# Stacking query and key terms on chip, with the projections one step later, in a fused attention and expert kernel

## The chip, the cores and the metric

One core of one Trainium2 chip runs the whole program. The metric is the device time of one execution in microseconds (us). A kernel is run several times on the chip and the median counts; the profile shows one further execution, and its span runs from the first to the last instruction.

## The reference

Sixteen sequences of 512 tokens with 256 channels pass through one pre-norm layer: banded attention with 16 heads of 16 channels, then a mixture of eight experts of which each token uses two. Cut to what matters:

```python
xa = layernorm(x)                                    # x is 16 x 512 x 256
q, k, v = heads(xa @ Wq + bq), heads(xa @ Wk + bk), heads(xa @ Wv + bv)
scores = einsum('bhqd,bhkd->bhqk', q, k) / sqrt(16)
scores = where(abs(i - j) <= half, scores, -1e30)    # half is at most 60, from the data
out = einsum('bhqk,bhkd->bhqd', softmax(scores), v)
x = x + per_head(out, W_o) @ Wfc + bfc
xm = layernorm(x)
gates = softmax(xm @ Wg + bg); top = the two largest
h = silu((xm @ W1[e] + b1[e]) * (xm @ W3[e] + b3[e]))
x = x + sum over top of gate * (h @ W2[e] + b2[e]) @ Wf + bf
```

Products of query, key and value projections and of scores are taken in half precision with every operand split into a high and a low part, so that a product is a sum of three terms.

## The kernel before, in words

The program has three stages: a setup that prepares weights, the attention stage (`build_attention`), and the experts (`build_experts`). The change lies in the attention stage alone.

The attention stage is written engine by engine. Each engine has its own instruction stream, in which a step `i` stands for one sequence and has 16 rounds `n` (line 872 on ScalarE, 1135 on VectorE, 1325 on TensorE). The order in a stream is the order in the code; semaphores hold the streams together. The steps run from -1 to 17. In a step the engines work on several sequences at once:

- `exps` and `score_for_exp`: the scores of sequence `i`, one window of 64 keys in each round, and their exponentials; `weigh_values` multiplies them with the values two rounds later.
- `score_for_max` and `row_max`: the same scores of the next sequence, three rounds ahead, of which VectorE (DVE) takes each row's maximum from `p_max`. `p_max` holds one round, so that TensorE (PE) may write round r only after `row_max` of round r - 1 (line 1254).
- In round 13 the maxima of sequence `i + 1` are transposed (`transpose_max`), scaled on ScalarE (ACT) into `m_rows` (`maxima`, line 811) and copied by SP's queue into one row of the stacked operand `qs` (`store_max`, line 606). `score_for_exp` of the next step's round 0 waits for these copies (line 1259).
- For sequence `i + 3`: the normalisation (`norm` on ACT, round 0), its transposes (`transposes("T", ...)`, rounds 2 and 3, with `transposed_hi` on ACT and `transposed_lo` on DVE), and the query and key projections (`project`, rounds 6, 9, 12 and 15; `scaled_qk` on ACT makes the value `qf` and its high part `qk_hi`, `split_qk` on GpSimd (POOL) the low part `qk_lo`). The value projections (`values`) of sequence `i + 1` stand in rounds 0 and 1.
- For sequences `i - 1` and `i - 2`: output projection, residual, second normalisation, gate and routing. POOL scatters a sequence's rows to the experts' regions (`scatter`, four indirect DMAs at a time).
- Every second step the weights of one expert are squared, scaled and split, by ACT (`squares`, `scaled_weights`) and POOL (`low_weights`). Even steps scale and split two of its three matrices at their end, odd steps the third.

A score's operand must hold three terms of a head in adjacent partitions: `qs` and `ks` have 128 partitions, of which each half holds 3 x 16 rows (high, low, high for queries; high, high, low for keys), and a 49th with the maxima in `qs`. Projections come out with another order of partitions, so SP moves them: `stage` (line 577) writes the six term pieces of the queries or keys into the DRAM tensor `qk_dram`, 128 KB in each DMA, and `stack` (line 586) reads them back in stacked order, 192 KB in each DMA. `gk` names the half of the heads: `gk` 0 is wanted in round 13 of the step before, `gk` 1 in round 5. Before the first step, `LEAD_BATCHES` = 2 sequences are projected, staged and stacked.

All projections, transposes and small products share the two banks of `p_sh`; `JOB_SLOTS` (line 94) lists which job stands in which round, and each job waits until the one two before it has been read out.

POOL's instructions of a step stand in the order of lines 731 to 763. `norm` there (line 668) makes the scale and shift of a normalisation; it holds one set of them, and waits until ACT has used up the last one:

```python
def norm(b):
    pool.wait_ge(s_mv1, b + 1)
    wait(pool, s_xn, b)
    rstd(var1, rs1)
```

Of the kernel before, what the change touches and what calls it, by code (L numbers as in the profile page):

```python
# [6 lines left out]
F16 = mybir.dt.float16  # L7
# [15 lines left out]
Q = 64  # L23
# [67 lines left out]
LEAD_BATCHES = 2  # L91
FIRST_STEP, LAST_STEP = -1, B + 1
PROMPT = B - 3
JOB_SLOTS = {0: ("V", 1, 0), 1: ("V", 1, 1), 2: ("T", 3, 0), 3: ("T", 3, 1), 4: ("D", -1, 0), 5: ("D", -1, 1), 6: ("QK", 3, 0),
             7: ("R", -2, 0), 9: ("QK", 3, 1), 10: ("G", -1, 0), 11: ("G", -1, 1), 12: ("QK", 3, 2), 13: ("M", 1, 0),
             14: ("G", -1, 2), 15: ("QK", 3, 3)}


def shared_bank_jobs():

    order = []
    for b in range(LEAD_BATCHES):
        order.extend(("T", b, c) for c in range(NC))
        order.extend(("QK", b, k) for k in range(4))
# [368 lines left out]
def build_attention(nc, io, keep):  # L473
    with ExitStack() as ctx:  # L474
# [85 lines left out]
        STACK_DMAS, STAGE_DMAS = 4, 6  # L560
        MROW_DMAS = 4
# [4 lines left out]
        def _(sp):  # L566
# [5 lines left out]
            def load_x(b):  # L572

                taken(sp, s_free, "D", b - HELD, 1)
                sp.dma_start(xt[b % HELD][:], io["x"][b].rearrange("(t p) d -> p t d", p=P)).then_inc(s_x[b % 2], 16)

            def stage(b, w):


                sp.wait_ge(s_qk, 4 * b + 2 * w + 2)  # L580
                for term, src in enumerate(((qk_hi, qk_lo, qk_hi), (qk_hi, qk_hi, qk_lo))[w]):
                    for e in range(2):
                        sp.dma_start(qk_dram[b % 2, w, :, e, term].rearrange("g p s -> p g s"),
                                     src[Q * e:Q * e + Q, 2 * w:2 * w + 2, :]).then_inc(s_stage[w], 16)

            def stack(b, gk, w):
# [1118 lines left out]
```

## Time and profile before

| | |
|---|---|
| median of 3 runs | 1511.99 us (1508.51 to 1519.24) |
| the profiled execution | 1513.79 us |
| its span, first to last instruction | 1512.0 us |
| mean granted TensorE clock | 0.892 of 2.4 GHz |
| busy: TensorE, weight loads | 1282.3 us (85%), 933.8 us (62%) |
| busy: VectorE, ScalarE, GpSimd | 964.1 us (64%), 798.6 us (53%), 648.4 us (43%) |
| mean busy share of the DMA engines by queue: SP and ACT's dynamic ones, POOL's | 31.2% and 5.9%, 13.1% |

Busy shares are means over the three stages, which have different limits. A row of the trace gives an instruction's start and its duration in us, its engine, its line, what it writes and reads, and in brackets the engine's idle time before it with what ended that. TensorE's matmuls overlap, so that a group's time there is from the first start to the last end.

### The profile page before, as it was taken

How to read it: one execution, taken by the hardware profiler on the slowest of the kernel's cores; microseconds unless marked ns; L12 is line 12 of the kernel's file. 1: busy time of each engine (PE TensorE's matmuls, PEld its weight loads, DVE VectorE, ACT ScalarE, POOL GpSimd, SP SyncE). 2: the span in 40 equal slices, each digit the busy share in tenths (PEclk: the TensorE clock that was granted, in tenths of full speed). 3: DMA queues.
4: the chain of work that ended last, by engine and by line, in shares of the span. 5: the costliest groups of instructions: out<-in, count | busy, mean ns of one | idle time of the engine just before them, and what ended most of it. 6: DMA issues, size and time to landing. Idle time of an engine off the chain costs nothing. (4 is left out here: it accounts for less than half of the span.)

```text
span 1512.0 us, 46360 instructions
## 1 busy us (share of the span) xinstructions
PE 1282.3 (85%) x18200; PEld 933.8 (62%) x18200; DVE 964.1 (64%) x2064; ACT 798.6 (53%) x1388; POOL 648.4 (43%) x682
## 2 busy tenths in 40 slices
PE   6667888998787878887888872699999999999996
PEld 5534455554454545544555442588888888888886
DVE  4224668677867686778657655366666666666664
ACT  1354756666456555664565530355555545555554
POOL 2031422535345435354552646154445544544454
PEclk9867998998888889988988765799999999999998
DMA  7465463554654544645454232446664484464543
GB/s 130 166 141 133 101 191 94 144 146 122 175 127 128 159 108 145 159 112 170 113 149 119 89 101 81 110 65 121 124 120 64 64 173 63 66 122 69 66 63 49
DMA packets 218473, 175.33 MB, mean 116 GB/s; under 512 B 126650, under 2 KB 190650, under 8 KB 218314
## 3 DMA queue, kind: packets, MB, share of 16 engines
q1 hardware_dynamic: 160906, 116.61, 31.2%
q0 software_dynamic: 25728, 33.78, 13.1%
q10 hardware_dynamic: 31680, 22.70, 5.9%
q8 instruction: 114, 1.87, 0.5%
q14 instruction: 45, 0.37, 0.1%
HBM read 66.32 MB, written 89.40 MB: 103 GB/s over the span
## 5 line engine op out<-in xcount | busy, mean ns | idle before, releaser
L973 DVE TENSOR_REDUCE mx<-p_max 128x4 f32<-128x736 f32 (+1 forms) x256 | 219.0, 856 | 186.0 <-PE p_max L1244 185.2
L807 ACT ACTIVATE probs<-p_exp,unscale 128x736 f32<-128x736 f32 (+1 forms) x256 | 210.4, 822 | 199.5 <-PE p_exp L1244 197.2
L1487 PE MATMUL p_h<-xt_parts,w_hi 128*128 128x256 f16 x1824 | 274.8, 273 | 3.1 <-DVE xt_parts L1575 3.1
L1579 DVE SCALAR_TENSOR_TENSOR t<-p_h,b,t 128x256 f32<-128x256 f32 x272 | 131.0, 483 | 162.9 <-ACT t L1526 159.2
L1624 POOL DMA_INDIRECT out<-yw,tokens x136 | 211.9, 1558 | 28.2 <-POOL tick L1623 18.3
L1623 POOL TENSOR_TENSOR tick<-tick 128x1 f32<-128x1 f32 x136 | 83.1, 611 | 270.2 <-ACT yw L1543 270.2
L1526 ACT ACTIVATE t<-p_h,b,undo 128x256 f32<-128x256 f32 x272 | 149.1, 559 | 93.8 <-PE p_h L1487 87.5
L1487 PEld LDWEIGHTS p_h<-xt_parts,w_hi 128*128 128x128 f16 x1824 | 178.7, 98 | 24.6 <-DVE t L1579 3.4
L1487 PE MATMUL p_h<-xt_parts,w_lo 128*128 128x256 f16 x912 | 174.5, 273 | 0.0
L1237 PE MATMUL p_max<-mask,ident_bf 64*64 64x368 bf16 (+1 forms) x1024 | 93.8, 356 | 86.6 <-DVE mx L973 85.0
L702 POOL DMA_INDIRECT routed<-rows,slots x128 | 129.5, 1012 | 47.6 <-issue 47.5
L1275 PE MATMUL p_out<-probs,v 64*32 64x184 f32 (+1 forms) x4096 | 147.9, 350 | 2.0 <-DVE out_t L983 2.0
L678 POOL TENSOR_TENSOR qk_lo<-qf,qk_hi 128x512 f16<-128x512 f32 x64 | 74.4, 1162 | 155.8 <-ACT qk_hi L791 155.5
L1237 PEld LDWEIGHTS p_max<-mask,ident_bf 64*64 64x64 bf16 x1024 | 30.1, 107 | 161.9 <-DVE mx L973 110.5
L1531 ACT ACTIVATE hf<-t 128x512 f32<-128x512 f32 x136 | 85.7, 630 | 78.0 <-DVE t L1579 78.0
L1499 PE MATMUL p_y<-w_hi,h_hi 128*128 128x256 f16 x456 | 124.3, 273 | 1.2 <-DVE y L1594 1.2
L1499 PE MATMUL p_y<-w_lo,h_hi 128*128 128x256 f16 x456 | 124.3, 273 | 0.0
L1499 PE MATMUL p_y<-w_hi,h_lo 128*128 128x256 f16 x456 | 124.3, 273 | 0.0
L666 POOL TENSOR_TENSOR rs<-var,neg_half 128x4 f32<-128x4 f32 x32 | 33.0, 1032 | 189.9 <-DVE var L937 111.9
L1237 PE MATMUL p_exp<-mask,ident_bf 64*64 64x368 bf16 (+1 forms) x1024 | 91.1, 346 | 22.2 <-ACT probs L807 21.9
L1588 DVE SCALAR_TENSOR_TENSOR h_lo<-hf,h_scale,h_hi 128x512 f16<-128x512 f32 x136 | 102.2, 751 | 10.1
L789 ACT ACTIVATE qf<-p_sh,qk_bias,unscale 128x512 f32<-128x512 f32 x64 | 49.8, 778 | 99.0 <-PE p_sh L1212 99.0
(240 smaller groups left out, 2704.4 us busy)
## 6 DMA issues: line engine op xcount, KB each, us to landing
qk_dram<-qk_hi SPq DMA_DIRECT2D x128, 128.0 KB, 2.9
qs<-qk_dram SPq DMA_DIRECT2D x64, 192.0 KB, 6.3
ks<-qk_dram SPq DMA_DIRECT2D x64, 192.0 KB, 7.5
x_in<-in_x SPq DMA_DIRECT2D x16, 512.0 KB, 4.6
qk_dram<-qk_lo SPq DMA_DIRECT2D x64, 128.0 KB, 2.8
w_mat<-in_W ACTq DMA_DIRECT2D x16, 512.0 KB, 5.7
out<-x_sb SPq DMA_DIRECT2D x16, 512.0 KB
w_split<-w_first_hi SPq DMA_DIRECT2D x8, 768.0 KB, 5.1
```

What stands on the lines that cost most here:

```text
L702: nc.gpsimd.indirect_dma_start(out=io["routed"], out_offset=bass.IndirectOffsetOnAxis(ap=slots[b % 3][:, j, t:t + 1], axis=0), in_=rows[b ...
L807: nc.scalar.activation(probs[r % 3][:, :, 0:hi - lo].rearrange("p (e s) w -> p e s w", e=2), p_exp[:, :, 0:2 * WIN].rearrange("p e (s w) - ...
L973: nc.vector.tensor_reduce(out=maxes, in_=p_max[:, :, 0:2 * WIN].rearrange("p e (s w) -> p e s w", s=2)[:, :, :, 0:hi - lo], axis=AX.X, op= ...
L1237: nc.tensor.matmul(out, keep["ident_bf"][Q * e:Q * e + Q, Q * e:Q * e + Q], keep["mask"][Q * e:Q * e + Q, None, off:off + hi - lo].to_broa ...
L1275: last = nc.tensor.matmul(p_out[32 * g:32 * g + 32, half, lo:hi], v[b % 3][rows_of, k, 4 * gk + g, :], probs[r % 3][rows_of, g, 0:hi - lo] ...
L1487: last = nc.tensor.matmul(p_h[:, m % KC, k, :], w[e][a][:, k, HID * c + P * m:HID * c + P * m + P], xt[:, x, c, :], start=(n == 0 and c == ...
L1499: last = nc.tensor.matmul(p_y[:, b, :], h[a][:, m, P * b:P * b + P], w[e][v][:, 2, D * m:D * m + D], start=(m == 0 and n == 0 and b % 2 == ...
L1526: nc.scalar.activation(t1[m][:], p_h[:, m % KC, 0, :], ACT.Identity, bias=kept["b13"][:, 0, e, m:m + 1], scale=kept["undo"][:, e:e + 1]).t ...
L1531: nc.scalar.activation(hf[q][:], t3[q][:], ACT.Silu).then_inc(s_silu, 1)
L1579: nc.vector.scalar_tensor_tensor(t3[m // 2][:, m % 2, :], p_h[:, m % KC, 1, :], kept["b13"][:, 1, e, m:m + 1], t1[m][:], ALU.add, ALU.mult ...
L1588: nc.vector.scalar_tensor_tensor(h[1][:, 2 * q:2 * q + 2, :], hf[q][:], kept["h_scale"][:, e:e + 1], h[0][:, 2 * q:2 * q + 2, :], ALU.mult ...
L1624: nc.gpsimd.indirect_dma_start(out=io["out"].rearrange("b s d -> (b s) d"), out_offset=bass.IndirectOffsetOnAxis(ap=tokens[:, b, :].bitcas ...
```

## The change

The DRAM tensor `qk_dram` and `stage` go. `stack` now copies from `qk_hi` and `qk_lo` straight into `qs` or `ks`, in six DMAs of 64 KB for each pair of `gk` and of query or key (16 partitions written, 64 read). A pair of the stacked operand now stands at `4 * gk + 2 * half + s` instead of `4 * half + 2 * gk + s`, so the maxima go in eight DMAs instead of four.

The projections of a sequence move from step `i + 3` to `i + 2`, and one sequence instead of two is projected ahead of the steps. The jobs get other rounds: transposes 0 and 1 (from 2 and 3), values 2 and 8 (from 0 and 1), projections 3, 6, 9 and 12 (from 6, 9, 12 and 15) in the order query half 0, key half 0, query half 1, key half 1. ACT's `norm` moves from round 0 to round 13, ahead of `maxima`. POOL and SP are put in order accordingly. Loads of `x`, the stores and the expert weights stay whole transfers.

```diff
-LEAD_BATCHES = 2
+LEAD_BATCHES = 1
...
-JOB_SLOTS = {0: ("V", 1, 0), 1: ("V", 1, 1), 2: ("T", 3, 0), 3: ("T", 3, 1), 4: ("D", -1, 0), 5: ("D", -1, 1), 6: ("QK", 3, 0),
...
+QK_ORDER = (0, 2, 1, 3)
+QK_SLOTS = (3, 6, 9, 12)
+JOB_SLOTS = {0: ("T", 2, 0), 1: ("T", 2, 1), 2: ("V", 1, 0), 3: ("QK", 2, 0), 4: ("D", -1, 0), 5: ("D", -1, 1), 6: ("QK", 2, 2),
...
@@ SP @@
-                for term, src in enumerate(((qk_hi, qk_lo, qk_hi), (qk_hi, qk_hi, qk_lo))[w]):
-                    for e in range(2):
-                        sp.dma_start(qk_dram[b % 2, w, :, e, term].rearrange("g p s -> p g s"),
-                                     src[Q * e:Q * e + Q, 2 * w:2 * w + 2, :]).then_inc(s_stage[w], 16)
...
+                sp.wait_ge(s_qk, 4 * b + 2 * gk + w + 1)
+                for term, src in enumerate(((qk_hi, qk_lo, qk_hi), (qk_hi, qk_hi, qk_lo))[w]):
+                    for e in range(2):
+                        p0 = Q * e + HD * term
+                        sp.dma_start(dst[p0:p0 + HD, HALF * gk:HALF * gk + HALF, :],
+                                     src[Q * e:Q * e + Q, 2 * w + gk, :]).then_inc(s_stack[gk][b % 2], 16)
...
-                    for half in range(2):
-                        sp.dma_start(qs[b % 2][p0:p0 + 1, HALF * half:HALF * half + HALF, :].rearrange("a g (k q) -> a (g k) q", q=Q),
-                                     m_rows[Q // 2 * e:Q // 2 * e + Q // 2, Q * half:Q * half + Q]).then_inc(s_mrow, 16)
+                    for gk in range(2):
+                        for half in range(2):
+                            pair, row = HALF * gk + 2 * half, Q // 2 * e + 2 * NK * gk
+                            sp.dma_start(qs[b % 2][p0:p0 + 1, pair:pair + 2, :].rearrange("a s (k q) -> a (s k) q", q=Q),
+                                         m_rows[row:row + 2 * NK, Q * half:Q * half + Q]).then_inc(s_mrow, 16)
@@ POOL, in a step @@
-                if exists(i + 2) and i > FIRST_STEP:
-                    split_qk(i + 2, 3)
...
-                if exists(i + 3):
-                    split_qk(i + 3, 0)
+                if exists(i + 2):
+                    split_qk(i + 2, 0)
+                    split_qk(i + 2, 2)
...
-                if exists(i + 3):
-                    split_qk(i + 3, 2)
+                if exists(i + 2):
+                    split_qk(i + 2, 3)
@@ ACT, in a step @@
-                wait(act, s_stage[k // 2], 16 * STAGE_DMAS * b)
+                if b:
+                    act.wait_ge(s_stack[k % 2][(b - 1) % 2], 16 * STACK_DMAS * ((b - 1) // 2 + 1))
...
-                    if exists(i + 3) and n == 0:
+                    if exists(i + 3) and n == 13:
                         norm(i + 3)
                     if exists(i + 1):
-                        if n in (0, 1):
-                            scaled_values(i + 1, n)
+                        if n in (2, 8):
+                            scaled_values(i + 1, n // 8)
                         if n == 13:
                             maxima(i + 1)
```

The order of the streams shows what moves. On ACT, the last rounds of an even step before: `probs` are the exponentials (rounds 13 to 15 and 0 of the next step), `m_rows` the maxima, `w_mat` and `w_first_hi` an expert's weights, `qf` and `qk_hi` a projection, `xn` the normalised sequence.

```order
L807 ACTIVATE probs<-p_exp,unscale 128x736 [waits s_pv,s_st]
L815 ACTIVATE m_rows<-p_sh 64x128 [waits s_mrow,s_full0]
L858 ACTIVATE w_mat<-w_mat,w_inv 128x1024
L860 ACTIVATE w_first_hi<-w_mat 128x1024
L807 ACTIVATE probs<-p_exp,unscale 128x736 [waits s_pv,s_st]
L858 ACTIVATE w_mat<-w_mat,w_inv 128x1024
L860 ACTIVATE w_first_hi<-w_mat 128x1024
L807 ACTIVATE probs<-p_exp,unscale 128x4x124 [waits s_pv,s_st]
L789 ACTIVATE qf<-p_sh,qk_bias,unscale 128x512 [waits s_full0,s_stage1,s_qk]
L791 ACTIVATE qk_hi<-p_sh,qk_bias,unscale 128x512
L807 ACTIVATE probs<-p_exp,unscale 128x4x124 [waits s_pv,s_st]
L774 ACTIVATE xn<-x_in,shift,rs 128x256 [waits s_full1,s_rs1]
```

The same place on ACT in the changed kernel, from round 13 on, with `xh` the high part of a transposed sequence:

```order
L793 ACTIVATE probs<-p_exp,unscale 128x736 [waits s_pv,s_st]
L759 ACTIVATE xn<-x_in,shift,rs 128x256 [waits s_full1,s_rs1]
L759 ACTIVATE xn<-x_in,shift,rs 128x256 x3
L801 ACTIVATE m_rows<-p_sh 64x128 [waits s_mrow,s_full1]
L844 ACTIVATE w_mat<-w_mat,w_inv 128x1024
L846 ACTIVATE w_first_hi<-w_mat 128x1024
L793 ACTIVATE probs<-p_exp,unscale 128x736 [waits s_pv,s_st]
L844 ACTIVATE w_mat<-w_mat,w_inv 128x1024
L846 ACTIVATE w_first_hi<-w_mat 128x1024
L793 ACTIVATE probs<-p_exp,unscale 128x4x124 [waits s_pv,s_st] x2
L767 ACTIVATE xh<-p_sh 128x512 [waits s_full1,s_full0]
```

The four instructions of the normalisation moved ahead of `m_rows`, and the projection of round 15 is gone from this place.

On POOL, from round 13 of an even step into the odd step behind it, before: `rs` and `shift` are `norm`, `routed` the scatter, `w_first_lo` the low parts of expert weights, `qk_lo` is `split_qk`, `rows<-x2n` the low part of the rows to be scattered (`low_rows`).

```order
L666 TENSOR_TENSOR rs<-var,neg_half 128x4 [waits s_xn,s_mv1]
L673 TENSOR_TENSOR shift<-less,rs 128x4
L678 TENSOR_TENSOR qk_lo<-qf,qk_hi 128x512 [waits s_free1]
L698 COPY rows<-rows 128x4 [waits s_scat2]
L702 DMA routed<-rows,slots 69632x518 x4
L712 TENSOR_TENSOR w_first_lo<-w_mat,w_first_hi 128x1024 [waits s_whi] x2
L678 TENSOR_TENSOR qk_lo<-qf,qk_hi 128x512 [waits s_free0]
L724 TENSOR_TENSOR rows<-x2n,rows 128x4x256 [waits s_hi2]
L712 TENSOR_TENSOR w_first_lo<-w_mat,w_first_hi 128x1024 [waits s_whi]
```

The same place on POOL in the changed kernel:

```order
L652 TENSOR_TENSOR rs<-var,neg_half 128x4 [waits s_xn,s_mv1]
L659 TENSOR_TENSOR shift<-less,rs 128x4
L664 TENSOR_TENSOR qk_lo<-qf,qk_hi 128x512 [waits s_free0]
L684 COPY rows<-rows 128x4 [waits s_scat2]
L688 DMA routed<-rows,slots 69632x518 x4
L698 TENSOR_TENSOR w_first_lo<-w_mat,w_first_hi 128x1024 [waits s_whi] x2
L710 TENSOR_TENSOR rows<-x2n,rows 128x4x256 [waits s_hi2]
L698 TENSOR_TENSOR w_first_lo<-w_mat,w_first_hi 128x1024 [waits s_whi]
```

The second `qk_lo` left this stretch; `rs` still waits for `s_xn`, which ACT's moved normalisation now raises in round 13.

## Rows read from the trace of the kernel before

**Rows 1.** Busy time by engine in one stretch, the attention steps
```profile
core 0: us, PE busy (x) PEld busy (x) DVE busy (x) ACT busy (x) POOL busy (x), PEclk, DMA share, GB/s
...
145.60:901.00 755.40, 633.36 (x12526) 376.58 (x12529) 526.64 (x1156) 442.10 (x635) 334.28 (x331) 0.86 0.49 132
```

**Rows 2.** Waits from 229 to 776: us in total, times, longest
```profile
DVE mx L973 <- PE p_max L1244: 115.6, 71, 3.3
```

**Rows 3.** VectorE's `gates`: group from 145 to 905, one line's durations, timeline
```profile
L1033 DVE TENSOR_TENSOR gates<-ge,gs 128x32 f32<-128x32 f32 x15 | 17.4, 1158 | 1.1
...
L1033 DVE TENSOR_TENSOR gates<-ge,gs x16: 191/192/3504, 234.4 to 925.5; 128x32 f32<-128x32 f32 x16
...
480.93 3.49 DVE L1033 TENSOR_TENSOR gates<-ge,gs 128x32 f32<-128x32 f32 x1
```

**Rows 4.** Timeline of POOL, step 6 round 13 to step 7
```profile
466.58 1.03 POOL L666 TENSOR_TENSOR rs<-var,neg_half 128x4 f32<-128x4 f32 x1 [10.86 <-DVE var L937]
...
474.94 4.23 POOL L712 TENSOR_TENSOR w_first_lo<-w_mat,w_first_hi 128x1024 f16<-128x1024 f32 x2
479.12 1.16 POOL L678 TENSOR_TENSOR qk_lo<-qf,qk_hi 128x512 f16<-128x512 f32 x1
480.24 2.06 POOL L724 TENSOR_TENSOR rows<-x2n,rows 128x1024 f16<-128x1024 f32 x1
482.26 2.11 POOL L712 TENSOR_TENSOR w_first_lo<-w_mat,w_first_hi 128x1024 f16<-128x1024 f32 x1
```

**Rows 5.** Timeline of PE in step 7
```profile
487.27 0.42 PE L1237 MATMUL p_max<-mask,ident_bf 64*64 64x248 bf16 x4 [4.59 <-DVE mx L973]
...
489.23 3.78 PE L1291 MATMUL p_sh<-wc,att 128*128 128x256 f32 x8
...
494.45 1.99 PE L1291 MATMUL p_sh<-wc,att 128*128 128x256 f32 x8
```

**Rows 6.** Timeline of ACT, step 6 round 13 to step 7 round 0
```profile
466.04 0.87 ACT L807 ACTIVATE probs<-p_exp,unscale 128x736 f32<-128x736 f32 x1
466.80 0.27 ACT L815 ACTIVATE m_rows<-p_sh 64x128 f16<-64x128 f32 x1
...
472.44 0.66 ACT L807 ACTIVATE probs<-p_exp,unscale 128x496 f32<-128x496 f32 x1
...
475.93 2.07 ACT L774 ACTIVATE xn<-x_in,shift,rs 128x256 f32<-128x256 f32 x4
```

**Rows 7.** Timeline of SP's queue, ends of steps 6 and 13
```profile
467.09 2.47 SPq L612 DMA_DIRECT2D qs<-m_rows  x4
...
814.08 3.32 SPq L612 DMA_DIRECT2D qs<-m_rows  x4
```

**Rows 8.** Timeline of PE, first rounds of step 7, start of step 14
```profile
474.19 0.28 PE L1237 MATMUL p_exp<-mask,ident_bf 64*64 64x248 bf16 x4
...
476.44 0.35 PE L1237 MATMUL p_max<-mask,ident_bf 64*64 64x368 bf16 x4
...
480.20 0.66 PE L1200 MATMUL p_sh<-ident,xn 128*128 128x128 f32 x4
...
818.90 0.42 PE L1237 MATMUL p_exp<-mask,ident_bf 64*64 64x248 bf16 x4
```

**Rows 9.** DMA issues, KB each, median us from issue to landing
```profile
qk_dram<-qk_hi SPq DMA_DIRECT2D x128, 128.0 KB, 2.9
...
ks<-qk_dram SPq DMA_DIRECT2D x64, 192.0 KB, 7.5
```

**Rows 10.** Timeline ahead of step 0: POOL's first split, first `p_max`, first `p_exp`
```profile
84.41 1.16 POOL L678 TENSOR_TENSOR qk_lo<-qf,qk_hi 128x512 f16<-128x512 f32 x1 [9.91 <-ACT qk_hi L791]
...
105.15 0.30 PE L1237 MATMUL p_max<-mask,ident_bf 64*64 64x248 bf16 x4
...
143.66 0.42 PE L1237 MATMUL p_exp<-mask,ident_bf 64*64 64x248 bf16 x4
```

**Rows 11.** Timeline of DVE and POOL in step 6, round 9
```profile
452.25 4.27 DVE L926 TENSOR_SCALAR x2n<-x_sb,mv,rs 128x256 f32<-128x256 f32 x4
...
452.21 2.35 POOL L716 TENSOR_TENSOR x_in<-x_in,bfc_row 128x1024 f32<-128x1024 f32 x1
```

More of the change, by code:

```diff
@@ L103, in shared_bank_jobs @@
         order.extend(("T", b, c) for c in range(NC))
-        order.extend(("QK", b, k) for k in range(4))
+        order.extend(("QK", b, k) for k in QK_ORDER)
     for i in range(FIRST_STEP, LAST_STEP + 1):
@@ L558, in build_attention @@
         block = ctx.enter_context(nc.Block())
[L560 to L561 removed]
+        STACK_DMAS = 12
+        MROW_DMAS = 8
         HALF = PAIRS // 2
@@ L617, in store @@
                 sp.dma_start(io["out"][b].rearrange("(t p) d -> p t d", p=P), x2[:]).then_inc(s_x2st, 16)
-            load_x(0)
-            load_x(1)
-            for b in range(LEAD_BATCHES):
-                stage(b, 0)
-                load_x(b + 2)
-                stage(b, 1)
-                for gk in range(2):
-                    for w in range(2):
-                        stack(b, gk, w)
-            for i in STEPS:
-                if 2 <= i + 1 < B:
-                    stack(i + 1, 1, 0)
-                    after_round(i, 1)
-                    stack(i + 1, 1, 1)
+            for b in range(4):
+                load_x(b)
+            for gk in range(2):
+                for w in range(2):
+                    stack(0, gk, w)
+            for i in STEPS:
+                if 1 <= i + 1 < B and i > FIRST_STEP:
+                    for w in range(2):
+                        stack(i + 1, 1, w)
                 if stored_expert(i) is not None:
+                    after_round(i, 2)
                     store_high_weights(stored_expert(i))
-                if exists(i + 2) and i > FIRST_STEP:
-                    after_round(i, 2)
-                    stage(i + 2, 1)
                 if exists(i + 5):
@@ L724, in low_rows @@
                 nc.gpsimd.tensor_tensor(rows[b % 3][:, :, D:2 * D], x2n[:], rows[b % 3][:, :, 0:D], ALU.subtract).then_inc(s_lo2, 1)
-            for b in range(LEAD_BATCHES):
-                norm(b)
-                for k in range(4):
-                    split_qk(b, k)
+            norm(0)
+            norm(1)
+            for k in QK_ORDER:
+                split_qk(0, k)
             norm(2)
             for i in STEPS:
-                if exists(i + 2) and i > FIRST_STEP:
-                    split_qk(i + 2, 3)
                 if exists(i - 2):
@@ L864, in gate_exp @@
                 nc.scalar.activation(ge[:], lg[:], ACT.Exp).then_inc(s_ge, 1)
-            for b in range(LEAD_BATCHES):
-                norm(b)
-                for c in range(NC):
-                    transposed_hi(b, c)
-                for k in range(4):
-                    scaled_qk(b, k)
+            norm(0)
+            for c in range(NC):
+                transposed_hi(0, c)
+            for k in QK_ORDER:
+                scaled_qk(0, k)
+            norm(1)
             for i in STEPS:
@@ L1316, in rank @@
                                  skip_group_check=True).then_inc(s_full[bank], 1)
-            for b in range(LEAD_BATCHES):
-                for c in range(NC):
-                    transposes("T", b, c, xn, s_xn)
-                for k in range(4):
-                    project(b, k)
+            for c in range(NC):
+                transposes("T", 0, c, xn, s_xn)
+            for k in QK_ORDER:
+                project(0, k)
             for r in range(MAX_LEAD):
```

72 lines of the change are left out of this document (31 added, 41 removed).

## Prediction, made before the changed kernel ran

> **What bounds the kernel now.** I read the busy time by stage first. The change touches only the attention stage (145.6 to 901 us) and the work ahead of it. In this stage TensorE (PE) is busy 633 of 755 us, VectorE (DVE) 527, ScalarE (ACT) 442, GpSimd (POOL) 334 [rows 1]. No engine is full, so waits that take turns set the time, and the next view was that of waits. Over 11 steps (229 to 776 us, 49.7 us each) the largest one on the main chain is DVE's wait for `p_max`: 115.6 us in 71 waits [rows 2], 1.6 us each. `score_for_max` and `row_max` hand one `p_max` back and forth, so whatever delays one delays both. The reader should look for an instruction of DVE or PE that comes late inside this pair. No wait of PE on `s_stack`, the trip through DRAM, is among the large ones: what the change shortens was already hidden.
>
> One late instruction is `gates`, a tiny operation on DVE. Its 15 instances took 17.4 us, though the median one takes 0.19 and the longest 3.50 [rows 3], so 17.4 - 15 x 0.19 = 14.5 us are too much. They fall on steps 5, 7, 9, 11 (3.3 each) and 13 (1.5). The timeline of POOL shows why: its operations stand back to back from 474.94 to 484.37 [rows 4], and `gates`, issued at 480.93, ends at 484.42, with the last of them. PE meanwhile waits 4.59 us for DVE and then runs eight matmuls in 3.78 us which later take 1.99 [rows 5], nearly twice as long, as if at half the clock (an inference from the two durations; the stage's mean granted clock is 0.86 of 2.4 GHz, [rows 1]). So a long wait is paid twice.
>
> The other delay is the end of a step. Take T = 466.04, the start of round 13's `exps` in step 6. ACT writes `m_rows` at 466.80 to 467.07, T + 1.03 [rows 6]. SP then issues four DMAs from 467.09 in 2.47 us, 0.62 each [rows 7], and PE starts the next step's first `p_exp` at 474.19 [rows 8], T + 8.15. Between them stand the `probs` of rounds 14 and 15 on ACT, which the scores of round 0 follow.
>
> **The change part by part.** All sums are against the profiled execution, 1513.8 us; the median of the runs, 1512.0, is 1.8 lower.
>
> *A. End of a step.* ACT now runs the normalisation `xn`, 2.07 us, ahead of `m_rows` in round 13, and the 0.1 us between instructions goes with it: 1.97 us later, T + 3.00. SP then issues eight copies instead of four: 2 x 2.47 + 0.04 between them is 4.98, so the last is issued at T + 8.0. What lies between the last issue and `p_exp` is bounded by the same event in two steps: in step 6 it is no more than 474.19 - 469.56 = 4.6, where the copies were not what came last; in step 13 SP's four issues end at 817.40 and `p_exp` starts at 818.90 [rows 7, 8], 1.5 us. Below, it is about 0. I take 1.0, so `p_exp` at T + 9.05. The other input comes at the same time: ACT's `probs` of rounds 14 and 15 are pushed by the same 1.97, so the last one (start 472.44 + 0.66 = 473.10, [rows 6]) ends at T + 9.03. Against T + 8.15 that is +0.9 a step. It counts in the 10 or so steps whose start isn't swallowed by POOL's blocking anyway: +9.0. The `xn` that leaves round 0 (475.93) gives ACT nothing there, since ACT waits in the first rounds for scores.
>
> *B. The blocked gates.* POOL's `rs` waits for ACT to have used the last `rs` and `shift`. Today it starts at 466.58, T + 0.54, released by DVE's `var` [rows 4]. Now it waits for the `xn` of round 13, which ends at T + 2.9, 2.4 later. From there POOL's chain (`rs`, a split, a scatter, low parts) ran 17.79 us to 484.37; without the one `qk_lo` that moved away (1.16, of which 1.12 show) 16.67. It ends at 468.95 + 16.67 = 485.62, 1.25 later than before. `gates` arrives at its place in step 7, later by A's 0.9, at 481.8, which is still inside the run of POOL operations. So it stays blocked, to a later end: 5 steps x 1.25 = +6.25.
>
> The row of `gates` shows it waiting from 480.93 through the boundary at 482.26 between two POOL operations, to the end of the second [rows 3, 4]. The Trainium skill ("SBUF — State Buffer", section "Who interferes with whom") says that an instruction of VectorE with two inputs in SBUF contends with GpSimd's reads, and that whoever issues first holds the shared ports for one instruction while the other is blocked. By that rule `gates` would enter at the boundary; the trace shows it staying out, and I go by the trace. The time by the rule is rival F1.
>
> *C. Ahead of step 0.* One sequence instead of two is projected first. POOL's first `qk_lo` stands at 84.41 to 85.57 and the first `p_max` at 105.15 [rows 10], behind the work of both sequences. Now the twelve DMAs for the first half of the heads follow the splits: 85.57 + 12 x 0.62 = 93.0. Landing isn't shown for a copy within the chip; the nearest rows are 2.9 us for the 128 KB write and 7.5 for the 192 KB read back, from issue to landing [rows 9]. Less the 0.6 of the issue itself that is 2.3 or 6.9; 1.0 is my lower bound. I take 2.3, as these are smaller than either and issued alike: `p_max` at 95.4, a gain of 9.7 (5.1 to 11). Step -1 now carries the second sequence's projections, and its end gets `xn` and four more issues (1.97 + 2.47), less the little that was hidden: 4.2 lost before the first `p_exp` at 143.66. Net -5.5 (-2.4 to -7).
>
> *D. First rounds.* The values stood in rounds 0 and 1, and a pass of them holds PE from about 474.19 to 476.44, 2.25 us [rows 8]; a transposition takes 0.66. PE reaches the second round's `p_max` earlier, but it may not write it before DVE's `row_max`, and that has the same pace as before. Upper bound of the gain 2.25 - 0.66 = 1.6 a step; a longer wait at the step's start could cost one more stretch at the lower clock, 3.78 - 1.99 = 1.8. I take -0.2 x 10 = -2.
>
> *E. What I cost at nothing.* The second value pass goes to round 8, where DVE is the late one: `x2n` in round 9 takes 4.27 us beside POOL's `x_in` of 2.35 [rows 11], and covers it. POOL's order with two splits behind each other brings `x2n` -1.3 to +0.5 a step. For the stacks, SP issues 24 DMAs for queries and keys, as against 12 + 8 before: with `m_rows` 32 instead of 24 in a step, 20 us of 50. The last of a half must land before the `p_max` that uses it in round 13 or round 5; the split of half 0 is done by round 9, so 12 x 0.62 = 7.5 us and a landing fit with some 4 us to spare. If that cover is gone, PE waits in round 13 and all behind it moves, a us for each us. ACT's added wait (`scaled_qk` for the last sequence's stack) is for copies issued about a step earlier, and nothing stands behind it then.
>
> Sum: +9.0 + 6.25 - 5.5 - 2 = +7.75, so 1521.5 as profiled, 1520 as a median.
>
> **Rivals.**
>
> S, slower by more: `p_exp` waits for `m_rows`. Eight issues at the pace of step 13 (3.32 for four) take 6.64 instead of 4.98, +1.66 a step, and the longer idle time brings PE to the lower clock once, +1.8. A is then 0.9 + 1.66 + 1.8 = 4.4, ten times 44; with B and C, 44 + 6.25 - 5.5 = +45, near 1556. It decides from the point where `p_exp` stands more than 1 us behind ACT's last `probs`. For it: SP now has a third more issues, and this is the one place where a DMA's end is on the chain. Against: in step 6 the four issues were at 0.62.
>
> F1, same by a hair's breadth: `gates` slips in at the boundary of `low_rows` and the last low part, 0.9 us earlier than at present in spite of the shift. B is then -0.9 x 5 = -4.5 and the sum -3: 1509. For it: the shifted arrival may meet an idle moment of POOL. Against: the row that waits through the boundary.
>
> F2, faster: POOL and DVE fall out of step, and `gates` is free in all five steps (-3.3 x 5 = -16.5), rounds 0 and 1 gain their bound (-1.6 x 10 = -16), and A is hidden behind work of PE that the shorter rounds leave. With C: -16.5 - 16 - 5.5 = -38, 1474. For it: POOL's chain is shorter by a split, and moves. Against: three things must go well at once, and `rs` is now released later.
>
> That the DRAM trip was on the path and its removal shortens every step is a fourth way; the absence of waits for it leaves it a chance inside F2's.
>
> **How the numbers follow.** Forecast 0.45, with a range of its own of 1505 to 1533 (C and E's bounds, A at 0 to 1.9 a step); S 0.27; F2 0.15; F1 0.13. A measurement of this kernel tells about 1% (15 us) from no change. Faster, under 1497: F2 and a little of the forecast, 0.17. Slower, over 1527: S and a fifth of the forecast, 0.35. Same: 0.48. The range takes the forecast, F1, most of S and part of F2: 1490 to 1552.
>
> **What would show it.** In the changed profile: first `p_exp` of a step at T + 9, with ACT's last `probs` ending just ahead of it (A) or far ahead (S); `rs` released by ACT and not by `var`, and `gates` still at 3 us and more in odd steps (B); first `p_max` near 95 (C); rounds 0 and 1 at the pace of before (D); no wait of PE for a stack in rounds 5 and 13 (E). The prediction is wrong if steps differ from before by more than 2 us other than at their ends and at `gates`, or if a wait for a stack shows up.

## The result: one per cent slower, and the profile after

| | before | changed |
|---|---|---|
| median of 10 runs each | 1513.97 us (1508.51 to 1522.47) | 1529.55 us (1523.36 to 1535.32) |
| ratio, with its 95% interval | 1 | 1.0099 (1.0071 to 1.0127) |
| span of the profiled execution | 1512.0 us | 1528.5 us |
| mean granted TensorE clock | 0.892 | 0.885 |

The changed kernel is 15.6 us slower by its median. Ratios, here and below, leave out the runs that lie more than 1.5% above the fastest of their kernel (two, both of the last kernel in the table of experiments). By stage, with the busy times of each engine (the columns are those of [rows 1]):

```profile
136.10:918.60 782.50, 644.90 (x12579) 385.23 (x12587) 520.30 (x1158) 453.40 (x643) 337.77 (x334) 0.84 0.33 102
918.60:1528.50 609.90, 551.18 (x4992) 490.53 (x4975) 383.36 (x779) 306.63 (x687) 286.78 (x307) 0.95 0.51 88
```

The attention steps begin 9.5 us earlier (136.1 for 145.6) and last 27.1 us longer (782.5 for 755.4). No engine has much more to do than in [rows 1] (the largest rise is TensorE's, 644.9 for 633.4 us): it is mostly a matter of waits. The DMA share of the stage fell from 0.49 to 0.33, so the trip through DRAM is really gone, and the time did not fall with it. The waits of the changed kernel from 229 to 780 us, the answer to [rows 2]:

```profile
DVE mx L959 <- PE p_max L1230: 132.6, 62, 6.5
POOL rs L652 <- ACT xn L759: 123.0, 10, 14.4
...
PEld p_exp L1223 <- DMA qs<-m_rows: 27.7, 10, 4.5
...
PE p_exp L1223 <- DMA qs<-m_rows: 24.4, 10, 4.2
```

Two of these are new. POOL's `rs` is now released by ACT's `xn`, as part B said. And PE waits for the copies of `m_rows` in ten of ten step ends, 2.4 us each, up to 4.2; in the kernel before no such line stands in the same list. Where that happens is seen at the end of step 6 (ACT first, then SP's queue, then PE), which answers [rows 6 to 8]:

```profile
470.17 0.87 ACT L793 ACTIVATE probs<-p_exp,unscale 128x736 f32<-128x736 f32 x1
470.93 2.07 ACT L759 ACTIVATE xn<-x_in,shift,rs 128x256 f32<-128x256 f32 x4
472.90 0.26 ACT L801 ACTIVATE m_rows<-p_sh 64x128 f16<-64x128 f32 x1
...
478.54 0.66 ACT L793 ACTIVATE probs<-p_exp,unscale 128x496 f32<-128x496 f32 x1
```

```profile
473.19 5.01 SPq L606 DMA_DIRECT2D qs<-m_rows  x8
...
525.09 4.98 SPq L606 DMA_DIRECT2D qs<-m_rows  x8
```

```profile
479.67 0.42 PE L1223 MATMUL p_exp<-mask,ident_bf 64*64 64x248 bf16 x4 [1.16 <-DMA qs<-m_rows]
...
533.24 0.42 PE L1223 MATMUL p_exp<-mask,ident_bf 64*64 64x248 bf16 x4 [3.94 <-DMA qs<-m_rows]
```

With T = 470.17 (round 13's `probs`), `m_rows` ends at T + 2.99, the eight issues at 478.20, T + 8.03, and `p_exp` starts 1.47 behind them, T + 9.50. ACT's last `probs` end at 479.20, T + 9.03, 0.47 ahead. One step on, the issues end at 530.07 and `p_exp` starts at 533.24, 3.17 behind them, while ACT's last `probs` (end 528.47) had been ready for 4.77 us.

The five parts can be sized in the two traces by the starts of `p_exp`: its first one, and in each of 15 steps (0 to 14) the stretches from round 0 to 5, 5 to 13, and 13 to the next step's round 0. Each figure of the table is the sum over the 15 steps, changed less before, in us.

| stretch | forecast | measured |
|---|---|---|
| up to the first `p_exp` (C) | -5.5 | -8.2 (135.44 less 143.66) |
| rounds 0 to 4 (B and D) | +6.25 - 2 = +4.25 | -1.3 |
| rounds 5 to 12 (E) | 0 | +0.9 |
| rounds 13 to 15, the ends of steps (A) | +9.0 | +25.7 |
| from the last step's first `p_exp` to the end | 0 | -0.5 |
| sum | +7.75 | +16.6 (spans: +16.5) |

So by the sums all of the loss, and more, is at the ends of steps. The sum of rounds 5 to 12 hides larger parts: single steps there are from 3.3 us shorter (step 4) to 2.3 longer (step 12).

In step 7, the place of [rows 3 to 5], here are POOL's run, `gates` on DVE, and PE around its wait:

```profile
473.14 1.03 POOL L652 TENSOR_TENSOR rs<-var,neg_half 128x4 f32<-128x4 f32 x1 [14.42 <-ACT xn L759]
...
485.67 2.06 POOL L710 TENSOR_TENSOR rows<-x2n,rows 128x1024 f16<-128x1024 f32 x1
487.69 2.12 POOL L698 TENSOR_TENSOR w_first_lo<-w_mat,w_first_hi 128x1024 f16<-128x1024 f32 x1
```

```profile
487.51 2.36 DVE L1019 TENSOR_TENSOR gates<-ge,gs 128x32 f32<-128x32 f32 x1
```

```profile
489.02 0.60 PE L1198 MATMUL p_sh<-xh,wq_hi 128*128 128x512 f16 x2
489.46 0.59 PE L1198 MATMUL p_sh<-xl,wq_hi 128*128 128x512 f16 x2
489.89 0.59 PE L1198 MATMUL p_sh<-xh,wq_lo 128*128 128x512 f16 x2
492.71 0.30 PE L1223 MATMUL p_max<-mask,ident_bf 64*64 64x248 bf16 x4 [2.23 <-DVE mx L959]
...
493.85 3.42 PE L1277 MATMUL p_sh<-wc,att 128*128 128x256 f32 x8
```

`gates` is still blocked until POOL's run ends (in steps 5, 7, 9 and 11, and no longer in step 13), but for 2.36 us instead of 3.49, and PE has a projection (1.5 us) to do meanwhile, so that its wait is 2.23 instead of 4.59.

Ahead of step 0 the answer to [rows 10]:

```profile
96.03 0.42 PE L1223 MATMUL p_max<-mask,ident_bf 64*64 64x248 bf16 x4 [7.57 <-DMA ks<-qk_lo]
...
135.44 0.42 PE L1223 MATMUL p_exp<-mask,ident_bf 64*64 64x248 bf16 x4 [2.09 <-DMA qs<-m_rows]
```

### The profile page after: what moved, and what is told of

Read it like the earlier page. It is cut to its first block and busy times, and to the rows that moved or that the text cites. A ratio compares the mean times of both kernels' runs of the same rounds, so it can differ in the third digit from the quotient of the medians.

```text
span 1528.5 us, 46490 instructions
## 1 busy us (share of the span) xinstructions
PE 1278.9 (84%) x18200; PEld 935.9 (61%) x18200; DVE 956.7 (63%) x2064; ACT 802.4 (52%) x1388; POOL 647.6 (42%) x682
## 3 DMA queue, kind: packets, MB, share of 16 engines
q0 software_dynamic: 25728, 33.78, 12.8%
## 5 line engine op out<-in xcount | busy, mean ns | idle before, releaser
L1609 POOL DMA_INDIRECT out<-yw,tokens x136 | 212.0, 1559 | 28.3 <-POOL tick L1608 18.3
L1472 PEld LDWEIGHTS p_h<-xt_parts,w_hi 128*128 128x128 f16 x1824 | 178.1, 98 | 24.4 <-DVE t L1564 3.7
L1261 PE MATMUL p_out<-probs,v 64*32 64x184 f32 (+1 forms) x4096 | 152.2, 359 | 10.5 <-DVE out_t L969 6.7
L1573 DVE SCALAR_TENSOR_TENSOR h_lo<-hf,h_scale,h_hi 128x512 f16<-128x512 f32 x136 | 102.2, 751 | 10.1
L1472 PEld LDWEIGHTS p_h<-xt_parts,w_lo 128*128 128x128 f16 x912 | 89.2, 98 | 10.5
```

The costliest lines, as they stand in the source:

```text
L1261: last = nc.tensor.matmul(p_out[32 * g:32 * g + 32, half, lo:hi], v[b % 3][rows_of, k, 4 * gk + g, :], probs[r % 3][rows_of, g, 0:hi - lo] ...
L1472: last = nc.tensor.matmul(p_h[:, m % KC, k, :], w[e][a][:, k, HID * c + P * m:HID * c + P * m + P], xt[:, x, c, :], start=(n == 0 and c == ...
L1573: nc.vector.scalar_tensor_tensor(h[1][:, 2 * q:2 * q + 2, :], hf[q][:], kept["h_scale"][:, e:e + 1], h[0][:, 2 * q:2 * q + 2, :], ALU.mult ...
L1609: nc.gpsimd.indirect_dma_start(out=io["out"].rearrange("b s d -> (b s) d"), out_offset=bass.IndirectOffsetOnAxis(ap=tokens[:, b, :].bitcas ...
```

## The experiments

The theory after the result, M: the copies of `m_rows` set the start of a step, since they are written 2 us later and are twice as many. Its rival P: ACT's last `probs`, pushed back by `xn`, set it, and the copies come in just beside. B is the theory of the blocked `gates`. Ratios are to the kernel before on the same chip, with their 95% intervals; the stretches are those of the table above, in us against the kernel before, from one profiled execution each. Its time has a column of its own, since it can lie at either edge of a kernel's runs; the kernel before has 1513.79 there. The stretch behind the last step's first `p_exp` is not shown (-0.5 to -5.9).

| | median us | profiled us | ratio | first `p_exp` | rounds 0 to 4 | 5 to 12 | ends |
|---|---|---|---|---|---|---|---|
| changed kernel | 1529.55 | 1530.26 | 1.0099 (1.0071 to 1.0127) | -8.2 | -1.3 | +0.9 | +25.7 |
| norm behind maxima | 1515.73 | 1511.61 | 1.0010 (0.9987 to 1.0032) | -9.1 | +0.9 | -0.3 | +8.4 |
| copies in halves | 1504.66 | 1505.22 | 0.9930 (0.9909 to 0.9951) | -10.0 | 0.0 | -1.0 | +5.1 |
| POOL's norm late | 1516.73 | 1510.94 | 1.0017 (0.9993 to 1.0040) | -9.4 | -14.2 | +0.8 | +22.4 |
| before, eight copies | 1519.63 | 1530.12 | 1.0031 (0.9993 to 1.0068) | +3.8 | +4.5 | +2.8 | +6.4 |
| halves, POOL late | 1497.56 | 1492.14 | 0.9909 (0.9885 to 0.9933) | -10.1 | -12.8 | +1.9 | +4.7 |
| halves, POOL late, norm in round 15 | 1482.90 | 1480.97 | 0.9823 (0.9776 to 0.9870) | -12.4 | -4.3 | +3.1 | -17.8 |
| values in rounds 8 and 15 | 1529.80 | 1525.64 | 1.0128 (1.0069 to 1.0188) | -3.8 | -16.1 | +4.3 | +33.3 |
| POOL late, norm in round 15 | 1503.29 | 1504.09 | 0.9938 (0.9907 to 0.9968) | -8.7 | -10.2 | +4.5 | +7.8 |
| all, values in 8 and 15 | 1504.79 | 1503.16 | 0.9910 (0.9873 to 0.9948) | -8.9 | -13.3 | +6.1 | +9.7 |

**ACT's norm behind `maxima`, in the same round.**

```diff
-                    if exists(i + 3) and n == 13:
-                        norm(i + 3)
...
                         if n == 13:
                             maxima(i + 1)
+                    if exists(i + 3) and n == 13:
+                        norm(i + 3)
```

> The changed kernel with ACT's norm behind maxima instead of ahead of it, in the same round 13. Theory M (the copies of m_rows set the start of the next step's first p_exp: written 3.0 us behind round 13's exps, eight issues in 5.0 to 6.2, landed 1.2 to 1.8 later): m_rows is written 2 us earlier; where ACT's last probs end just ahead of p_exp (ends of even steps, 0.4 to 0.8) the gain stops at about 0.5, at the ends of odd steps (p_exp 2.8 to 4.8 behind the probs) it is 2.0: 7 x 0.5 + 7 x 2.0 = 17.5 us less than the changed kernel, about 1512. Theory P (ACT's probs, pushed back by xn, set it): no change, 1527 to 1531.

14 us came back by the medians; in the profiled execution the ends of steps went from +25.7 to +8.4, 17.3 us. At the end of step 6 `p_exp` is released by ACT now, as M has it where the gain stops:

```profile
470.02 0.66 ACT L793 ACTIVATE probs<-p_exp,unscale 128x496 f32<-128x496 f32 x1
```

```profile
470.82 0.42 PE L1223 MATMUL p_exp<-mask,ident_bf 64*64 64x248 bf16 x4 [0.83 <-ACT probs L793]
```

P, by which nothing should have changed, falls: only the order of two things on ACT was exchanged, and the last `probs` come no earlier against T (T + 9.02 at the ends of even steps, as before this edit). The ends of odd steps 3 to 11 still wait for the copies, by 0.2 to 2.2 us.

**Half of the copies waited for.** Rounds 0 to 7 of a step use one half of the heads (`gk` 0), rounds 8 to 15 the other, so the copies of the second half need not be there at round 0.

```diff
-        s_mrow = sem("s_mrow")
+        s_mrow = [sem(f"s_mrow{gk}") for gk in range(2)]
...
-                for e in range(2):
-                    p0 = Q * e + 3 * HD
-                    for gk in range(2):
+                for gk in range(2):
+                    for e in range(2):
+                        p0 = Q * e + 3 * HD
...
-                if n == 0:
-                    pe.wait_ge(s_mrow, 16 * MROW_DMAS * (b + 1))
+                if n % NK == 0:
+                    pe.wait_ge(s_mrow[n // NK], 8 * MROW_DMAS * (b + 1))
```

> The changed kernel with the eight copies of m_rows in the order of the heads' halves and two semaphores: p_exp of round 0 waits for the first four copies only, that of round 8 for the other four. Theory M: four issues (2.5 us) less in the wait, again no more than 0.5 at the ends of even steps and 2.5 at the ends of odd ones: 7 x 0.5 + 7 x 2.5 = 21 us less than the changed kernel, about 1509. Theory P: no change, 1527 to 1531.

25 us came back (forecast 21), and 20.6 of them at the ends of steps. Of the single edits it is the only one that makes the changed kernel faster than the kernel before (by 0.7%; its interval leaves out no change). The number of copies and the lateness of `m_rows` are two parts of one chain: at the ends of even steps either cure alone leaves ACT's `probs` as the next thing, and `p_exp` starts at T + 9.17 with both.

**Eight copies in the kernel before**, with its norm left in round 0.

```diff
-        MROW_DMAS = 4
+        MROW_DMAS = 8
...
                     for half in range(2):
-                        sp.dma_start(qs[b % 2][p0:p0 + 1, HALF * half:HALF * half + HALF, :].rearrange("a g (k q) -> a (g k) q", q=Q),
-                                     m_rows[Q // 2 * e:Q // 2 * e + Q // 2, Q * half:Q * half + Q]).then_inc(s_mrow, 16)
+                        for gk in range(2):
+                            pair, row = HALF * half + 2 * gk, Q // 2 * e + 2 * NK * gk
+                            sp.dma_start(qs[b % 2][p0:p0 + 1, pair:pair + 2, :].rearrange("a g (k q) -> a (g k) q", q=Q),
+                                         m_rows[row:row + 2 * NK, Q * half:Q * half + Q]).then_inc(s_mrow, 16)
```

> The kernel before with eight copies of m_rows in place of four, nothing else. Theory M with a margin: there p_exp stood 3.6 to 4.6 us behind the last issue, and a copy lands in 1.2 to 1.8, so 2.5 us more of issues fit in nearly all step ends: 1514, within 6. Rival (each issue more is paid at each step's end): 15 x 2.5 = 37 us slower, about 1551.

Within the forecast, by 0.4 us; its interval includes no change, and the rival's 37 us are out. The execution that was profiled took 10.5 us more than the median, so the stretches show more than the median does. The waits show how close it comes to the edge: four of ten step ends now wait.

```profile
PE p_exp L1239 <- DMA qs<-m_rows: 4.3, 4, 2.1
```

So twice the copies nearly fit where `m_rows` is written at T + 1. It is the two edits together that use up the margin.

**POOL's norm late.**

```diff
                 if exists(i + 2):
                     split_qk(i + 2, 1)
-                if exists(i + 4):
-                    norm(i + 4)
...
                     low_weights(split_expert(i), 1)
+                if exists(i + 4):
+                    norm(i + 4)
```

> The changed kernel with POOL's norm (rs, shift) behind the step's low weights instead of ahead of the last split, so that POOL no longer stands waiting for ACT's xn in round 13. Theory B (gates is blocked while POOL's operations run back to back, and the end of that run depends on when rs is released): the run ends about 4 us earlier (wait 2.9, rs and shift 1.2), gates takes 0.19 instead of 2.1 to 2.4 in steps 5, 7, 9 and 11, and these steps lose about 2 us each: 8 us less than the changed kernel, about 1521. Rival: the passes of values and projection that PE has in rounds 2 and 3 now cover the blocked gates, or POOL's later operations block another instruction: within 3 us of 1529.5.

13 us came back by the medians, of 8 forecast; in the profiled execution most of it lies in rounds 0 to 4 (from -1.3 to -14.2) and 3.3 at the ends. POOL's run and `gates` in step 7:

```profile
477.19 2.07 POOL L710 TENSOR_TENSOR rows<-x2n,rows 128x1024 f16<-128x1024 f32 x1
479.22 2.12 POOL L698 TENSOR_TENSOR w_first_lo<-w_mat,w_first_hi 128x1024 f16<-128x1024 f32 x1
```

```profile
481.13 0.26 DVE L1019 TENSOR_TENSOR gates<-ge,gs 128x32 f32<-128x32 f32 x1
```

```profile
485.38 1.99 PE L1277 MATMUL p_sh<-wc,att 128*128 128x256 f32 x8
```

`gates` takes 0.26, and the eight matmuls behind it 1.99 us instead of 3.42: the wait is paid twice, as the prediction had said, and the forecast of 8 had left the second payment out. By the code the new place fits only since the change moved ACT's norm to round 13, which wants POOL's part most of a step later than round 0 did; in the kernel before it wasn't tried.

**Both of them.**

> Both edits at once: p_exp of round 0 waits for the first four copies of m_rows only, and POOL's norm stands behind the low weights; ACT's norm stays ahead of maxima in round 13. If the two waits are of different places (step ends, and rounds 2 to 4 of odd steps) their gains add: 25 + 13 = 38 us less than the changed kernel, about 1492. Rival: gates, free of POOL, was only hiding a wait for something else, and the gains overlap by more than half of the smaller one: 1498 or more.

The profiled execution shows both gains (rounds 0 to 4 at -12.8, ends at +4.7) and took 1492.1, the sum that was forecast; but it is the shortest of its runs (1492.14 to 1502.05). The median of 1497.6 is 32 us below the changed kernel, between the sum of 38 and the rival's bound of 1498, and nearer to the latter. Whether the gains overlap stays unclear.

**ACT's norm in round 15 as well** (`n == 13` becomes `n == 15` ahead of `norm(i + 3)`), with both edits above.

> As halves and pool_late together, and ACT's norm moved on to round 15, behind the last exps. With half the copies waited for, the ends of even steps are set by ACT's last probs, 9.0 us behind round 13's exps, of which xn makes 2.0. Theory N: these come 2.0 earlier, 7 x 2.0 = 14 us less than with norm in round 13, about 1478. Rival: xn now stands between the last probs and the next step's first ones and ahead of the transposition in round 0, which must wait for it, so that at most half of it is got back: 1485 to 1492.

1482.9 us, on the border between the theory and the rival as they were written. Both had started from 1492; against the measured 1497.6 the gain is 14.7 us, theory N's 14, where the rival allowed half. A second set of runs of the same kernel:

> The kernel of norm15_halves once more, on the same chip as the run with the value passes late: 1478 to 1488.

It gave 1480.41 (ratio 0.9768, 0.9736 to 0.9800). The ends of steps are now 17.8 us shorter than in the kernel before. The end of step 7, the one with 3.94 us of waiting above:

```profile
498.07 0.67 ACT L793 ACTIVATE probs<-p_exp,unscale 128x496 f32<-128x496 f32 x1 [0.71 <-PE p_exp L1231]
498.64 2.06 ACT L759 ACTIVATE xn<-x_in,shift,rs 128x256 f32<-128x256 f32 x4
```

```profile
499.10 0.28 PE L1224 MATMUL p_exp<-mask,ident_bf 64*64 64x248 bf16 x4
499.21 0.28 PE L1231 MATMUL p_exp<-qs,ks 49*64 49x124 f16 x8
499.42 0.54 PE L1262 MATMUL p_out<-probs,v 64*32 64x184 f32 x16
500.85 0.63 PE L1187 MATMUL p_sh<-ident,xn 128*128 128x128 f32 x4 [0.89 <-ACT xn L759]
```

`p_exp` starts 5.6 us behind T = 493.50, instead of 11.16 in the changed kernel and 8.15 before. What the rival had in mind is there too, if smaller: the transposition waits 0.89 us for `xn`. Against this, PE keeps its higher clock through the end. The windows of this stretch here, and of the stretch behind the long wait in the changed kernel (the granted clock is the third figure from the end):

```profile
495.30:501.40 6.10, 4.87 (x108) 3.71 (x100) 2.77 (x6) 5.39 (x11) 4.55 (x5) 1.00 0.25 80
```

```profile
529.30:533.20 3.90, 0.00 (x0) 0.00 (x0) 0.93 (x1) 0.21 (x2) 2.99 (x4) 0.50 0.38 125
533.20:538.60 5.40, 5.36 (x76) 3.10 (x76) 2.08 (x4) 2.14 (x3) 2.24 (x2) 0.50 0.42 134
538.60:545.00 6.40, 6.23 (x167) 3.99 (x174) 5.73 (x14) 3.97 (x7) 0.00 (x0) 1.00 0.19 54
```

In the changed kernel PE works at 1.2 GHz for 5.4 us behind the wait; a transposition takes 1.11 us there and 0.63 here. That the wait lowered the clock isn't shown: in the 6.3 us ahead of it (523.0 to 529.3) PE was busy for 6.29 us, and the mean granted clock was already 0.66.

**The same without the halves.**

> ACT's norm in round 15 and POOL's norm late, all eight copies waited for at once. Theory M: m_rows is written 1.0 us behind round 13's exps and lands at 1.0 + 5.0 + 1.5 = 7.5 instead of 9.5: 14 x 2 = 28 us less than with POOL's norm late alone (1516.7), about 1489, if xn in round 15 costs nothing; with the rival of the run before (xn between the probs) half of that, about 1503.

1503.3, the figure with the rival of the run before, but not for its reason, since `xn` in round 15 cost little there. Over ten step ends (229 to 750 us) all still wait for `m_rows`, less than in the changed kernel (24.4 in ten):

```profile
PE p_exp L1223 <- DMA qs<-m_rows: 19.5, 10, 3.5
```

In these ends `m_rows` is written at T + 1.02 as the sum had it, but the eight issues end at T + 6.0 to 7.3 (forecast 6.0) and `p_exp` starts 1.2 to 3.6 us behind them (forecast 1.5): T + 7.4 to 9.6 in place of 7.5. Why the copies take longer here is open.

**Values in rounds 8 and 15**, in place of 2 and 8, on the changed kernel.

```diff
-JOB_SLOTS = {0: ("T", 2, 0), 1: ("T", 2, 1), 2: ("V", 1, 0), 3: ("QK", 2, 0), 4: ("D", -1, 0), 5: ("D", -1, 1), 6: ("QK", 2, 2),
-             7: ("R", -2, 0), 8: ("V", 1, 1), 9: ("QK", 2, 1), 10: ("G", -1, 0), 11: ("G", -1, 1), 12: ("QK", 2, 3), 13: ("M", 1, 0),
-             14: ("G", -1, 2)}
+JOB_SLOTS = {0: ("T", 2, 0), 1: ("T", 2, 1), 3: ("QK", 2, 0), 4: ("D", -1, 0), 5: ("D", -1, 1), 6: ("QK", 2, 2),
+             7: ("R", -2, 0), 8: ("V", 1, 0), 9: ("QK", 2, 1), 10: ("G", -1, 0), 11: ("G", -1, 1), 12: ("QK", 2, 3), 13: ("M", 1, 0),
+             14: ("G", -1, 2), 15: ("V", 1, 1)}
...
-                        if n in (2, 8):
-                            values(i + 1, n // 8)
+                        if n in (8, 15):
+                            values(i + 1, n // 15)
```

> The changed kernel with the value passes in rounds 8 and 15 instead of 2 and 8. Theory D (the passes in rounds 0 to 3 are not on the path in even steps and cover gates in odd ones): rounds 0 to 4 of even steps gain at most the pass of 1.45 us that leaves, 7 x 1.45 = 10 us, and odd steps lose their cover; 1520 to 1535. Rival (PE's work in rounds 0 to 3 sets the pace there): 15 x 1.45 = 22 us less, about 1508.

No change in the median (1529.8), inside theory D's range, but not by its reason: rounds 0 to 4 became 14.8 us shorter, two thirds of the rival's 22, and the ends 7.6 longer, the way up to the first `p_exp` 4.4 and rounds 5 to 12 3.4. The value pass costs time in round 2 and again in round 15.

**The same on the best kernel.**

> As norm15_halves (half the copies waited for, ACT's norm in round 15, POOL's norm late) with the value passes in rounds 8 and 15 as well. With the wait for m_rows gone from the step's end, PE's own work decides there: theory D (a pass costs where it stands when PE is the late one): round 15 takes what rounds 0 to 4 give, within 5 us of norm15_halves. Rival (in vlate the gain of rounds 0 to 4, about 1 us a step, was eaten by the wait for m_rows at the ends, which is gone here): 10 to 15 us less, about 1470.

Outside both forecasts: 24 us slower than the best kernel on the same chip (1480.41). At the end of step 7 the pass now stands between the last `probs` and `p_exp`, the pass's first and last rows with `p_exp` behind them:

```profile
509.43 0.43 PE L1212 MATMUL p_sh<-wv_hi,xh 128*64 128x128 f16 x4
...
511.77 0.43 PE L1212 MATMUL p_sh<-wv_hi,xl 128*64 128x128 f16 x4
...
512.74 0.42 PE L1224 MATMUL p_exp<-mask,ident_bf 64*64 64x248 bf16 x4
```

ACT's last `probs` end at 509.82, and `p_exp` starts 2.9 us behind them. PE was granted 0.50 of its clock there:

```profile
507.40:509.40 2.00, 2.00 (x41) 1.11 (x41) 1.02 (x2) 0.24 (x1) 1.50 (x2) 0.50 0.32 105
509.40:512.70 3.30, 3.30 (x68) 2.98 (x64) 0.38 (x2) 2.85 (x6) 1.72 (x2) 0.50 0.46 143
```

Why the clock fell in this place and not in the kernel with values in round 2 is open; in the 10 us ahead PE had been busy for about as much in both (9.1 of 10 us from 495 on here, 9.3 of 10.3 from 485 on there), and the runs of this kernel spread from 1486.76 to 1515.40 us. The clock of this place does not account for the 24 us: over the whole execution 0.902 was granted here and 0.899 in the second set of the best kernel. The ends of steps do, at +9.7 instead of -17.8.

## Why the prediction was right in its sum, and where not

The forecast was 1520 with a range of 1490 to 1552; measured were 1529.6. The sign and the range held. By the prediction's own bounds the result, over 1527, is one of "slower", to which it gave 0.35, and not one of "same" with 0.48. Of its five parts:

**A failed in size.** The place and the chain were right: in step 6 `m_rows` ends at T + 2.99 (3.00 forecast), the issues at T + 8.03 (8.0). Measured are +25.7 in 15 ends, 1.7 each, as against 9.0 forecast and 44 in S. Three terms of the sum were too small. The time from the last issue to `p_exp` was taken as 1.0 us, and is 1.2 to 1.8 in 14 of 15 ends and 3.17 in one: about 7 us more over the 13 ends that have the normalisation. The eight issues were taken as 4.98 us, and take from there up to 6.18: about 4 us. And the shift to T + 9.05 was counted in 10 ends and applies to these 13: 3.6 us. The last two ends, with twice the copies but no normalisation, add 2.

`p_exp` stands just behind ACT's `probs`, as A had it, at the ends of even steps 2 to 10, in which ACT scales weights between the exponentials (0.4 to 0.7 behind). At the ends of odd steps 3 to 11 the `probs` end at T + 6.4, and the copies alone hold `p_exp` back, by 3.1 to 4.8 us; that is rival S's condition, met at a price of 1.3 to 3.0 us an end against the kernel before, where S had 4.4. Norm behind `maxima` (-17.3 at the ends) and halves (-20.6) show that the wait is the cause. That the added copies alone cost little is shown by the kernel before with eight of them (ratio 1.0031, no change inside its interval). At the end of step 13, where the prediction had read a margin of 1.5 us, they do cost: this end is 2.2 us longer there, and 2.7 in the changed kernel, where it has no normalisation.

One reading under A was wrong. It has the scores of round 0 follow ACT's `probs` in the kernel before. In step 6 these end at 473.10, 1.09 us ahead of `p_exp`, and PE is still in the projection of round 15:

```profile
473.32 0.59 PE L1212 MATMUL p_sh<-xh,wk_lo 128*128 128x512 f16 x2
```

The change takes this projection out of round 15, so that the ends had something to gain, which the forecast put at nothing.

**B failed in sign.** POOL's run did end later, by 1.3 from T (19.6 behind it, 18.3 before), as the sum had it. But `gates` also came later, by more than its step did: DVE now does the two `xl` (0.68 each) ahead of it and so reaches `gates` 7.2 us behind the first `probs` of the step instead of 5.6. It is thus blocked for 2.36 instead of 3.49, and PE has a projection to cover part of it. Rounds 0 to 4 of steps 5, 7, 9, 11 and 13 measured -1.3, -1.2, +0.1, -3.0 and -2.3, 7.7 less, where +6.25 stood. The prediction had moved `gates` by A's 0.9 only, and left out what the moved transpositions put ahead of it on DVE. `gates` at 3 us and more, its own sign for B, was not seen: 2.1 to 2.4, and 0.20 in step 13.

**C** was right in its first number by its own sum: the twelve issues end at 94.0 and `p_max` starts at 96.03 (forecast 95.4). It had too much in the second: 4.2 us were to be lost again at the end of step -1, and 1 was. Its bound of -2.4 does not follow from its terms (5.1 - 4.2 is 0.9), and the measured -8.2 lies beyond the other bound of -7.

**D** was forecast at -2 and can't be taken apart from B in one number; in the even steps 4 to 12, where nothing is blocked, rounds 0 to 4 are 0.4 to 0.8 longer. A gain was forecast and there was none. The step that failed is what it left out: it counted the value passes that went from rounds 0 and 1, and not the one that came to round 2. In these steps rounds 0 and 1 are 0.2 to 1.4 us shorter, and round 2 is 1.0 to 1.8 longer; with the values in rounds 8 and 15 rounds 0 to 4 are 0.4 to 0.9 shorter than before. The lower clock at the ends isn't needed for it, since round 2 is 1.1 to 1.8 longer also with halves, POOL late and norm in round 15.

**E held** in its sum, +0.9 over rounds 5 to 12, and no wait of PE for a stack in rounds 5 and 13 stands in the list of waits. But the sum is luck: by steps it is made of -3.3 to +2.3, mostly in rounds 9, 10 and 12, where E had allowed -1.3 to +0.5 for `x2n`. The prediction had named more than 2 us in a step, other than at the ends and at `gates`, as a sign of being wrong, and five steps show it. What moves these rounds wasn't tried by a run.

The likeliest case was thus right by a sum in which misses partly cancelled, and so far by luck: +16.7 in A, -5.6 in B and D, -2.7 in C. F1 and F2 did not occur: `gates` waits through POOL's boundary again in four steps and is free in one, and no end was hidden. S's price for the clock (+1.8) is there in part (0.50 for 5.4 us behind the wait of step 7's end), though the clock had fallen ahead of that wait.

What was there to gain? The change took the projection out of round 15, and with the wait for `m_rows` removed the ends are 17.8 us shorter than before. At the end of step 7 ACT's last `probs` end at T + 5.24 there and at T + 5.43 in the kernel before, nearly alike, while `p_exp` follows them by 0.4 us instead of 2.7. This puts the gain down to the emptied round 15 rather than to `xn`, which stands behind the last `probs` in both; no run separates the two. In the changed kernel the wait took this gain and 25.7 us more. The value pass in round 15 (+9.7 at the ends instead of -17.8) shows that a pass there does cost.

## What to carry to other kernels

When a producer is moved later and its transfer is split into more pieces, take the sum of both at the place of the consumer, for each kind of step apart: here twice the copies alone nearly fitted in the margin, and with the later `m_rows` they did not. Wait for the part that is wanted next, not for the whole transfer: two semaphores were worth 25 us. And an operation whose user has been moved later can be moved later too; POOL's norm had a new slack of most of a step, by the code, which the change had left unused.

## What the runs showed of the hardware

- A DVE operation with two inputs in SBUF (`gates`) that is issued 0.2 us ahead of the end of one POOL operation was not let in at the boundary to the next: issued at 487.51, with POOL's first operation ending at 487.73 and the second starting at 487.69, it ended at 489.87, after the second (489.81). The Trainium skill ("SBUF — State Buffer", section "Who interferes with whom") says that a VectorE instruction with two SBUF inputs contends with a GpSimd instruction that reads SBUF, and that the order of issue decides who blocks; the blocking agrees, but by the order of issue `gates` would have gone ahead of the second operation, and in these rows it did not.
- A copy of 2 KB within the chip takes 0.62 us to issue on SP's queue (4.98 for eight; trains of eight took up to 6.2). In the changed kernel PE's wait for a train ended 1.2 to 1.8 us behind the last issue in 14 of 15 step ends, and 3.2 us in one.
- In the kernel with values in rounds 8 and 15 on top of all edits, a stretch in which PE was busy throughout was granted 0.50 of the clock, with times that spread over 29 us from run to run; in the kernel without that edit the same stretch was granted 1.00.
